# The two 32-expert stages: a quarter of the tokens dense, the rest dealt to expert-sorted tiles by indirect DMA

### What does this kernel compute?

```
t      = rmsnorm(u) * ffn_norm_w                    # 2048 x 128
logits = t @ gate_w + gate_b                        # 2048 x 32
v, idx = top_k(logits, 4);  w = softmax(v)          # 4 of 32 experts for each token
for k in 0..3:                                      # e = idx[:, k]
    gate, up = split(t @ W_up[e])                   # 128 -> 2 x 128
    y       += w[:, k] * ((silu(gate) * up) @ W_down[e])   # 128 -> 128
x = x + 0.5 * u + 0.5 * y
```

### What does the change do?

Both window blocks change alike; the rest of the kernel stays. The 2048 tokens are split: 12 tiles (SPARSE) are dealt, 4 tiles (DENSE, the last chunk) go through all 32 experts. All products are now plain f32 matmuls, without high and low parts.

- In the window attention, SyncE also copies a blank table `blank_rows` over `slot_rows` in DRAM (80 tiles of 128 rows of 130 words, 5.3 MB, four transfers).
- A `Deal` holds all weights of the 32 experts in SBUF (6.3 MB, four transfers), loaded while `feature_norm` runs.
- `deal_tokens` replaces `router`. After the same choice of four experts it counts, for each expert, the tokens in each tile and in front of each token with two matmuls, forms running sums, and gives each pair (token, k) a slot in a list sorted by expert, in which each expert starts on a tile boundary. 12 tiles x 4 = 48 full tiles and up to 31 started ones make 80 tiles, or 20 groups of 4. GpSimd then scatters the rows (128 features, weight, home address) to their slots, one indirect DMA of 128 rows for each tile and k: 12 in this phase, 36 in the next.
- `slot_experts` replaces `experts`. It runs 52 items in the order of `timetable`: 22 experts on the dense chunk, then 20 groups with an expert after each second group. A group is loaded from DRAM, turned by four transposes, multiplied with weights at an address read into a register (four per group), its hidden values turned again, multiplied with the down weights, scaled by ScalarE with the row's weight, and scattered by GpSimd to each pair's home row in `slot_y` (4 indirect DMAs each). Every down product, of an expert or of a group, is four f32 matmuls of 128 columns; VectorE adds a dense expert's result up in four pieces of 128 columns. In the end SyncE loads the home rows of the 12 tiles, and TensorE sums the four rows of each token with multiplications by the identity.

```diff
+SPARSE = 12
+DENSE = NT - SPARSE
+GROUP = 4
+SLOT_GROUPS = (SPARSE * TOP + EXPERTS - 1 + GROUP - 1) // GROUP
+PAYLOAD = D + 2
+ROWS, TAKEN = 6, 3
+BANK_PARTS = 4
...
+    def scatter(self, pool, k):
+        for t in range(SPARSE):
+            pool.indirect_dma_start(
+                out=self.dram["slot_rows"][:, :],
+                out_offset=bass.IndirectOffsetOnAxis(ap=self.slots[:, k, t:t + 1], axis=0),
+                in_=self.rows[:, t, k, :], in_offset=None).then_inc(self.dealing.dealt, 16)
...
+def deal_tokens(nc, tag, sbuf, dram, h, deal):
...
+        def _(pe):
...
+            pe.wait_ge(loaded, 32)
+            pe.wait_ge(chosen_done, 1)
+            pe.matmul(counts[:].rearrange("p t e -> p (t e)"), sbuf["mean_w"][:],
+                      chosen[:, 0:S, :].rearrange("p t e -> p (t e)"), start=True, stop=True).then_inc(counted, 1)
+            pe.matmul(rank[:].rearrange("p t e -> p (t e)"), upper[:],
+                      chosen[:, 0:S, :].rearrange("p t e -> p (t e)"), start=True, stop=True).then_inc(ranked, 1)
...
+        def _(dve):
...
+            done(dve.tensor_copy(each[:], counts[:].rearrange("p t e -> p e t")))
+            done(dve.tensor_tensor_scan(flat(running), flat(keep), flat(each), 0.0, ALU.mult, ALU.add))
...
+            for k in range(K):
+                done(dve.tensor_tensor(at[:], over_tiles(sbuf["iota"][:, 0:E], S), over_experts(placef[:, 0:S, k], S),
+                                       ALU.is_equal))
+                done(dve.tensor_tensor(at[:], at[:], slot[:], ALU.mult))
+                done(dve.tensor_reduce(found[:, k, :], at[:], AX, ALU.add))
+                dve.tensor_copy(deal.slots[:, k, :], found[:, k, :]).then_inc(slots_done, 1)
...
+        def _(pool):
...
+            pool.wait_ge(slots_done, 1)
+            deal.scatter(pool, 0)
+            pool.wait_ge(rows_done, K * (S // 4))
...
+    order = timetable(lead=22, groups_between=2)
...
+            def turn(g):
+                at[g] = nc.values_load_multi_w_load_instructions(
+                    deal.tile_at[0:1, chunk(g, GROUP)], engines=[mybir.EngineType.PE], min_val=0,
...
+                for i in range(GROUP):
+                    mm = pe.transpose(turned[:, i, :], rows[g % ROWS][:, i, 0:D], sbuf["ident"][:])
...
+            def up(i):
...
+                if i >= 2:
+                    pe.wait_ge(hidden_done, i - 1)
...
+                    for which in range(2):
+                        mm = pe.matmul(gate_up[:, which, :], deal.bank[:, chunk(n * 3 + which, 128)],
+                                       h[:, SPARSE * 128:T], start=True, stop=True)
...
+                    for t in range(GROUP):
+                        mm = pe.matmul(by_tile(gate_up)[:, t, :], tokens[n % 2][:, t, :],
+                                       deal.bank[:, bass.ds(at[n][t], 256)], start=True, stop=True)
...
+            def turn_hidden(i, g):
...
+                for t in range(GROUP):
+                    mm = pe.transpose(turned_hidden[:, t, :], hidden[i % 4][:, chunk(t, 128)], sbuf["ident"][:])
...
+            def down(i):
...
+            for i in range(N + 3):
+                if group_at(i + 1) is not None:
+                    turn(group_at(i + 1))
+                if i < N:
...
+                    up(i)
+                if group_at(i - 2) is not None:
+                    turn_hidden(i - 2, group_at(i - 2))
+                if i >= 3:
+                    down(i - 3)
...
+            def take_y(i, g):
+                act.wait_ge(down_done, i + 1)
+                if g >= TAKEN:
+                    dealing.wait_scattered(act, g % TAKEN, g // TAKEN)
+                for t in range(GROUP):
+                    act.activation(y_sb[g % TAKEN][:, t, :], y[i % 2][:, t, :], ACT.Copy,
+                                   scale=rows[g % ROWS][:, t, D:D + 1]).then_inc(y_copied, 1)
...
+            def add_up(i, e):
...
+        def _(pool):
+            for k in range(1, TOP):
+                deal.scatter(pool, k)
+            for g in range(SLOT_GROUPS):
+                pool.wait_ge(dest_done, g + 1)
+                for t in range(GROUP):
+                    pool.wait_ge(y_copied, GROUP * g + t + 1)
+                    pool.indirect_dma_start(
+                        out=dram["slot_y"][:, :],
+                        out_offset=bass.IndirectOffsetOnAxis(ap=dest[g % TAKEN][:, t:t + 1], axis=0),
+                        in_=y_sb[g % TAKEN][:, t, :], in_offset=None).then_inc(dealing.scattered[g % TAKEN], 16)
...
-        feature_norm(nc, tag + "o", sbuf, u, h, EPS, center=False, weight=sbuf["win_norm"][:, 1:2])
-        parts = ExpertParts(p, dram["win_experts"], halves=1)
-        router(nc, tag + "r", sbuf, h, parts, sbuf["win_gate"], sbuf["win_gate_b"][:], dram["combine32"],
-               32, 4, False)
-        experts(nc, tag + "e", sbuf, parts, x, dram["combine32"], halves=1,
-                routed=32, shared=False, inner=u)
+        deal = Deal(p, dram, dealing)
+        feature_norm(nc, tag + "o", sbuf, u, h, EPS, center=False, weight=sbuf["win_norm"][:, 1:2], early=deal)
+        deal_tokens(nc, tag + "r", sbuf, dram, h, deal)
+        slot_experts(nc, tag + "e", sbuf, dram, x, h, u, deal)
```

More of the change, by code:

```diff
@@ L902, with window_attention @@
 HEAD_ORDER = [0, 2, 1, 3]
-def window_attention(nc, tag, sbuf, dram, q, k, v, spare):
+def window_attention(nc, tag, sbuf, dram, q, k, v, spare, dealing):
     UNITS = NT * KV
@@ L943, in _ @@
             sp.dma_start(sink[:, 0, :], dram["win_sink"]).then_inc(loaded, 16)
+            dealing.blank_slots(sp)
         @block.tensor
@@ L1140, in _, with __init__, begin, blank_slots @@
             dve.wait_ge(added, NCH)
-def window_block(nc, tag, sbuf, dram, x, h):
+TOP = 4
+EXPERTS = 32
+BANK = 384
+SPARSE = 12
+DENSE = NT - SPARSE
+GROUP = 4
+SLOT_GROUPS = (SPARSE * TOP + EXPERTS - 1 + GROUP - 1) // GROUP
+SLOT_TILES = SLOT_GROUPS * GROUP
+PAYLOAD = D + 2
+ROWS, TAKEN = 6, 3
+BANK_PARTS = 4
+class Dealing:
+    def __init__(self, nc, dram, sbuf):
+        self.dram, self.home = dram, sbuf["home"]
+        self.blanked, self.dealt = nc.alloc_semaphore("slots_blanked"), nc.alloc_semaphore("rows_dealt")
+        self.scattered = [nc.alloc_semaphore(f"y_scattered{s}") for s in range(TAKEN)]
+        self.use = -1
+    def begin(self):
+        self.use += 1
+    def blank_slots(self, sp):
+        for part in range(4):
+            at = chunk(part, SLOT_TILES * 32)
+            sp.dma_start(self.dram["slot_rows"][at, :], self.dram["blank_rows"][at, :]).then_inc(self.blanked, 16)
+    def wait_blanked(self, engine):
+        engine.wait_ge(self.blanked, 64 * (self.use + 1))
+    def wait_dealt(self, engine):
+        engine.wait_ge(self.dealt, 16 * TOP * SPARSE * (self.use + 1))
+    def wait_scattered(self, engine, s, groups):
+        every = len(range(s, SLOT_GROUPS, TAKEN))
+        engine.wait_ge(self.scattered[s], 16 * GROUP * (every * self.use + groups))
@@ new lines, with __init__, load @@
+class Deal:
+    def __init__(self, phase, dram, dealing):
+        self.dram, self.dealing = dram, dealing
+        self.bank = phase.sb("bank", [128, EXPERTS * BANK])
+        self.rows = phase.sb("rows", [128, SPARSE, TOP, PAYLOAD])
+        self.slots = phase.sb("slots", [128, TOP, SPARSE], U32)
+        self.share = phase.sb("share", [128, DENSE, EXPERTS])
+        self.tile_at = phase.sb("tile_at", [1, SLOT_TILES], mybir.dt.int32)
+        self.bank_loaded = [phase.sem(f"bank_loaded{s}") for s in range(BANK_PARTS)]
+    def load(self, sp):
+        for part in range(BANK_PARTS):
+            at = chunk(part, EXPERTS * BANK // BANK_PARTS)
+            sp.dma_start(self.bank[:, at], self.dram["win_bank"][:, at]).then_inc(self.bank_loaded[part], 16)
+    def scatter(self, pool, k):
[4 more added lines that the diff above has]
+                in_=self.rows[:, t, k, :], in_offset=None).then_inc(self.dealing.dealt, 16)
@@ L1145, in window_block @@
+def window_block(nc, tag, sbuf, dram, x, h, dealing):
+    dealing.begin()
     with Phase(nc, tag) as p:
@@ L1155, in window_block @@
                 window_qkv(nc, tag + "q", h, q, k, v, early)
-            window_attention(nc, tag + "a", sbuf, dram, q, k, v, h)
+            window_attention(nc, tag + "a", sbuf, dram, q, k, v, h, dealing)
             with Phase(nc, tag + "v") as weights:
@@ L2020, in build @@
             ("x", [128, T], F32), ("ident", [128, 128], F32), ("mean_w", [128, 128], F32),
-            ("zero_bf", [128, NC], BF16), ("iota", [128, 32], F32),
+            ("zero_bf", [128, NC], BF16), ("home", [128, SPARSE, TOP], F32), ("iota", [128, 32], F32),
             ("moe_gate", [128, 8], F32), ("moe_bias", [128, 8], F32),
@@ L2031, in build @@
         mixture(nc, "f2", sbuf, dram, x, h)
-        window_block(nc, "g1", sbuf, dram, x, h)
+        dealing = Dealing(nc, dram, sbuf)
+        window_block(nc, "g1", sbuf, dram, x, h, dealing)
         encoder_block(nc, "b1", sbuf, dram, x, h)
```

(16 more changed lines are left out.)

315 lines of the change are left out of this document (added).

### What did one profiled run look like?

One profiled execution on the slowest core, in us unless ns is written; L12 is line 12 of the kernel. 1 busy time (PEld: TensorE's weight loads), 2 busy tenths in 40 slices (PEclk: granted clock), 3 DMA queues, 4 the chain that ended last, 5 costly groups with the idle time before them and its releaser, 6 DMA issues. The chain is left out here.

```text
span 2676.0 us, 39008 instructions
## 1 busy us (share of the span) xinstructions
PE 2414.5 (90%) x12429; PEld 1458.6 (55%) x12429; DVE 2018.5 (75%) x4042; ACT 1425.3 (53%) x3042; POOL 831.3 (31%) x813
## 2 busy tenths in 40 slices
PE   9995999869988999899996599999669899989998
PEld 6872333248865555478884422222146555458887
DVE  5985777449988999278886188888349899639888
ACT  4652456626623877156664047667511578526665
POOL 3644222216544000146665100000006200016665
PEclk9997899989999999899998789999889999989999
DMA  2213111022130000034442601010222000014443
GB/s 90 86 38 100 30 42 42 7 86 87 59 87 5 1 1 1 11 135 157 156 148 53 168 17 40 22 40 5 35 44 64 5 1 1 9 44 150 149 149 125
DMA packets 104852, 166.68 MB, mean 62 GB/s; under 512 B 55170, under 2 KB 77570, under 8 KB 92850
## 3 DMA queue, kind: packets, MB, share of 16 engines
q1 hardware_dynamic: 87812, 162.77, 19.4%
q10 hardware_dynamic: 16896, 2.10, 0.5%
HBM read 145.36 MB, written 12.78 MB: 59 GB/s over the span
## 5 line engine op out<-in xcount | busy, mean ns | idle before, releaser
L1623 DVE TENSOR_REDUCE b1x_maxima<-b1x_m_bank 128x1 f32<-128x512 f32 x512 | 319.3, 683 | 59.6 <-PE b1x_m_bank L1557 58.7
L1643 ACT ACTIVATE b1x_probs<-b1x_e_bank 128x1024 f32<-128x1024 f32 x256 | 248.3, 1021 | 143.9 <-PE b1x_e_bank L1574 143.8
L1623 DVE TENSOR_REDUCE a1x_maxima<-a1x_m_bank 128x1 f32<-128x512 f32 (+3 forms) x384 | 191.3, 549 | 59.6 <-PE a1x_m_bank L1560 30.7
L1643 ACT ACTIVATE a1x_probs<-a1x_e_bank 128x1024 f32<-128x1024 f32 (+1 forms) x192 | 146.2, 812 | 132.1 <-PE a1x_e_bank L1574 131.9
L1557 PE MATMUL b1x_m_bank<-b1a_k_slot,b1a_q_slot 96*128 96x512 bf16 x512 | 186.7, 404 | 12.1 <-DMA b1a_q_slot<-scratch_q_parts 11.9
L1574 PE MATMUL b1x_e_bank<-b1a_q_slot,b1a_k_slot 128*128 128x512 bf16 x512 | 153.8, 383 | 1.5 <-DMA b1a_q_slot<-b1x_max_parts 0.5
L1557 PE MATMUL a1x_m_bank<-a1a_k_slot,a1a_q_slot 96*128 96x512 bf16 (+3 forms) x384 | 120.6, 351 | 21.3 <-POOL a1x_mask L1508 12.1
L1589 PE MATMUL b1x_o_bank<-b1x_probs,b1a_v_aug 128*32 128x512 f32 x1024 | 136.4, 605 | 0.4 <-ACT b1x_probs L1643 0.4
L598 POOL TENSOR_TENSOR g1e_low<-g1e_hidden,g1e_high 128x512 fp32r<-128x512 f32 x63 | 109.3, 1735 | 82.0 <-ACT g1e_high L714 82.0
L598 POOL TENSOR_TENSOR g2e_low<-g2e_hidden,g2e_high 128x512 fp32r<-128x512 f32 x63 | 109.3, 1735 | 82.0 <-ACT g2e_high L714 82.0
L1557 PEld LDWEIGHTS b1x_m_bank<-b1a_k_slot,b1a_q_slot 96*128 96x128 bf16 x512 | 41.6, 97 | 167.8 <-DVE b1x_maxima L1623 128.9
(11 more groups left out here) (598 smaller groups left out, 6750.7 us busy)
## 6 DMA issues: line engine op xcount, KB each, us to landing
g1e_share<-scratch_combine SPq DMA_DIRECT2D x32, 1024.0 KB, 4.9
g2e_share<-scratch_combine SPq DMA_DIRECT2D x32, 1024.0 KB, 4.9
f1e_share<-scratch_combine SPq DMA_DIRECT2D x9, 1024.0 KB, 4.8
f2e_share<-scratch_combine SPq DMA_DIRECT2D x9, 1024.0 KB, 4.8
g_w<-in_win_experts SPq DMA_DIRECT2D x64, 128.0 KB, 4.4
b1e_window<-scratch_bias_table SPq DMA_DIRECT2D x16, 320.0 KB, 4.6
f_w<-in_moe_w SPq DMA_DIRECT2D x18, 256.0 KB, 4.8
a1a_k_slot<-scratch_k_parts SPq DMA_DIRECT2D x24, 192.0 KB
```

Of the source, the lines that this page charges most:

```text
L1623: dve.tensor_reduce(maxima[:, k0 // NC, col:col + 1], bank[:, 0:width], AX, ALU.max).then_inc(m_taken, 1)
L1643: act.activation(probs[u % 2][:, 2 * pair:2 * pair + 2, 0:width], e_bank[pair][:, :, 0:width], ACT.Exp, scale=scale).then_inc(exp_done, 1)
```

### What were the times without the change?

| what | value |
|---|---|
| median of three runs | 2675.51 us |
| span of the profiled execution | 2676.0 us |
| experts of g1 | 1148.5 to 1420.5 us |
| router of g2 | 2379.3 to 2400.7 us |
| experts of g2 | 2400.7 to 2670.9 us |
| busy over the span | PE 90%, PEld 55%, DVE 75%, ACT 53%, POOL 31% |

### Did it help?

Change in run time: -4.4%.

The changed kernel takes 2554.2 us (median of four runs, 2552.44 to 2559.31) against 2674.5 us: ratio 0.9561, 95% interval 0.9546 to 0.9577. The forecast was 2559 us. The profiled execution has a span of 2557.5 us.

A forecast was written before the change was run, and what follows sets the result against it. TensorE, busy 90%, was taken as the bound. Per block 36.0 + 2.6 + 156.5 + 8 + 5 + 25 = 233 us against 291.5; two blocks save 117, so 2676.0 - 117 = 2559 us, range 2510 to 2655.

The forecast's parts named there:

- The prices of f32 products: TensorE's expert stage: 2.64 us per dense expert, 3.6 per group of four tiles, 156.5 us a block.
- The unknown price c: Time one scatter of 128 rows holds GpSimd: taken as 1.2 us, between 0.33 and 1.74.
- the rival's formula: Block time if GpSimd's scatters set the pace: 55.5 + 128c, 209 us at 1.2; paced or stalled, chance 0.20.
- The landing: Arrival of a scatter's data after issue, priced like the store of the share table: 2.6 us.
- Register loads: Four addresses a group on TensorE's queue, between 0 and 2 us: taken as 0.4 a group, 8 us a block.
- The lag: GpSimd just keeps pace, 9.6 us of scatters against TensorE's 9.84 per two groups and an expert; 5 us for slips.
- The sign that it had named for a pacing GpSimd: In the middle of the slot phase, TensorE's waits on evictions and those on scatters would grow.
- TensorE decides: Expert stage: TensorE's path at 233 us a block exceeds GpSimd's 209 at 1.2 us a scatter.
- GpSimd paces: Expert stage: scatters at 1.6 to 1.74 us make a block 260 to 278 us; paced or stalled, chance 0.20.
- Step 3: Dense lead ends at 96.7 us; 36 scatters end at 77.9, rows ready by 84.5, so hidden; TensorE's stream 156.5.
- The router: Start of a block: first scatter at 20.3 us, 12 scatters 14.4, phase change 1.3, ending at 36.0; 14.6 longer than before.
- The tail: Block end: last eviction 1.5, four scatters 4.8, landing 2.6, loads 13.4, products 1.85, last addition 0.75: 25 us.

The follow-up runs named there:

- the deal-late run: All 48 row scatters issued in the slot phase, none in the deal phase, against the changed kernel: 2565.7 us, ratio to before 0.9596.
- the changed kernel's last set: The changed kernel itself, unaltered, timed again as neighbour of later follow-up runs: 2551.2 us, ratio to before 0.9549.
- idle products: TensorE multiplies zeros in its two idle stretches (28 products ending the deal phase, 70 before the final sums), against the changed kernel: 2550.7 us.
- the run with both edits: Lead of 21 experts, the one left over behind the last group, plus zero multiplications in TensorE's idle stretches, against the changed kernel: 2544.0 us.

### Why was the prediction right, point by point?

The total came out within 5 us, but in part by errors that cancel, and along a path that the prediction had ruled out. Block g2, by the prediction's own steps:

| part | predicted | measured |
|---|---|---|
| router to TensorE's start | 36.0 | 39.8 (2322.2 to 2362.0) |
| cold start, stream, register loads, last eviction | 168.6 | 159.3 (to 2521.3) |
| GpSimd behind the last result (lag, four scatters) | 9.8 | 12.7 (to 2534.0) |
| landing, loads, sums, last addition | 18.6 | 18.8 (to 2552.8) |
| sum | 233.0 | 230.6 |

TensorE's part was put 9.3 us too long, nearly all of it the 8 us of register loads, and the router and GpSimd's part 6.7 too short.

- *The prices of f32 products held.* A lead expert takes 2.61 us by the chain (an `up` starts at 2374.51, the next at 2377.12), predicted 2.64; 9.6 us for two groups and an expert, predicted 9.84. They were read from start to start of other phases' streams, not from mean durations, which are 0.59 us for a record that costs 0.43.
- *The unknown price c* was taken at 1.2 between 0.33 and 1.74 and measured 1.265. This is luck as much as judgement: the end at 1.74 would, by the rival's formula, have made a block 278 us. The landing, priced by the store of a table at 2.6, took 2.2. The Trainium skill (DMA: Bandwidth & Descriptors, Anatomy of one DMA) puts most of a DMA's fixed 2 us into the write receipt. The traces agree as far as they go: the landing does not hold the issuer, since the next scatter is issued 1.265 us after one that lands 2.23 us after its issue. How much of the 2.23 us is the receipt they don't show.
- *Register loads* were over-priced: 8 us charged, none measured. The bounds held, the choice inside them did not. The Trainium skill (same page, Latency and other measured facts) gives a floor of 0.6 us; the trace has 0.33 us for the instruction on TensorE's queue, and the measurement decides. The step's "12 us or more" is 20 x 0.6, one load a group, and not four in a row as it says; one a group is what the trace has.
- *The lag* was under-priced, and for a reason: the step compared 9.84 with 9.6 and let TensorE decide. At 1.265 the eight scatters take 10.1, GpSimd paces the middle, and its lag grows from group to group to 12.7 us. The sign that it had named for a pacing GpSimd, waits on scatters in the middle, is weak here (6.2 us in all, the longest 3.2), and the three buffers, which hold the results of 12 scatters, take up most of the lag. So of the prediction's two mechanisms, "TensorE decides" is refuted from the first result on (4 experts moved forward: 23 us more), and the rival's "GpSimd paces" is right, at c = 1.265 instead of the 1.6 and more which that rival had assumed. The rival's formula, 55.5 + 128c, gives 217 here; the missing 13 us are the wait between the last row scatter and the first result scatter, 23.7 us (2409.4 to 2433.1) where it had 16.5 for landing, rows and pipeline, the 3.9 us before GpSimd's first scatter in the slot phase, and a first scatter 2.3 us late.
- *Both formulas left out the mixed path*, and that is where the reasoning failed: TensorE's lead up to the first result, then GpSimd's 80 scatters. An estimate with the prediction's own terms: the lead ends at 96.7, the first group needs 10 more, 80 scatters at 1.2 take 96, landing and sums 18.6: 221 us, or 2536 in all. That lies in the range too, but it is not the number that was forecast. With 1.265 and the router's 3.8 us it gives 230.3, against 230.6 measured. The 233 came close because it held 8 us for register loads that did not come.
- *The rows were hidden, but barely.* Step 3 had them ready 12 us before the lead ends; the first load was issued at 2410.74 and takes 2.9 us in the runs where the chain passes over it, so the rows were there some 2.4 us before TensorE came for them at 2416.1. The step let the 36 scatters begin with no phase change, and at 1.2 us.
- *The router* was 3.8 us longer than said. The first scatter came at 22.6, not 20.3: VectorE's chain took 7.2 us, not 6.05 (the scan 0.96 and the slot sum 0.82, not 0.55 each), and from the first slots to GpSimd's first scatter passed 0.84 us that no term had. The 12 scatters took 15.0 us, not 14.4, and the phase change 2.1, not 1.3. That its length is on the path was right, but not as TensorE's idle time: the deal-late run shows that shortening it for TensorE alone gives nothing.
- *The tail* hit its 18.6 by two errors that cancel. The loads ran at 353 GB/s in this trace, not 274, but the sums, which the prediction put under the loads, started below full clock (0.64 over the first 6 us) and took 13.0 us behind the first landing.

```profile
2539.00:2545.00 6.00, 5.97 (x35) 5.98 (x36) 0.07 (x1) 0.00 (x0) 0.00 (x0) 0.64 0.96 353
```

- Still open: whether an order of work that brings the first result sooner, without moving the groups, would shorten the 23.7 us. It was not tried.

### What carries over to other kernels?

An engine whose instructions are busy 76% of their distance can be saturated; look for a constant distance from start to start, not at the busy share. When two engines run within a few per cent of each other, price the slower chain from its own first to its last instruction, with its start-up and its drain, and don't let the faster one's total stand for both. Work placed in front of such a chain costs its full length. Work placed behind its start costs nothing, as long as the other engine stays the cheaper of the two: an expert after each group made TensorE the slower one. And an indirect DMA is best used with many rows: 128 cost 1.265 us, 64 cost 1.20.

### What did the runs show of the hardware that was not expected?

- One indirect scatter holds GpSimd for 1.265 us at 128 rows of 512 B and 1.20 us at 64 rows; the distance was the same for rows of 520 B in the deal phase (2357.66 to 2358.92).
- Loads of the home rows moved 386 GB/s in the trace of the changed kernel's last set (353 in its first), where the busiest stretch looked at before had 274. The load of the weights ran at 439 in that trace (the row with the router's first products, above):

```profile
2531.10:2537.00 5.90, 5.84 (x36) 5.84 (x37) 0.17 (x1) 0.00 (x0) 0.00 (x0) 0.67 1.03 386
```

- After 5.2 us of idle products at 0.50 and 3.4 us at 0.99, a pause of 2.3 us was followed by a stretch at 0.68. In the run with both edits a longer pause, 3.8 us, was followed by 1.00, so the pause alone does not decide.
